# Top-2 expert layer: gated rows scatter-added onto the residual in the output, in place of separate rows and a combine stage

## The diff under test

The h2 rows are stored into the output tensor itself, and each image's x4 rows are added onto them by an accumulating DMA that GpSimd issues. The rows of m get 8 bytes more, which hold the token's two gates; routing stores them by one small transfer, and the gather brings them with the rows. For each slot VectorE picks the gate (by whether the slot is the token's first or second choice), divides by the weight scale, and multiplies product and bias by it. The scatter adds its rows onto the output, and skips the empty slots by a bound on the index; each scatter waits until the one before has landed, since both may add to one row. A gather waits for VectorE's read of the tile before, and not only for TensorE's. The scratch tensors of h2, x4 and expert rows, the residual sums and the combine stage are gone.

```diff
-    h2_dram = dram("h2_rows", [T, D], F32)
-    x4_dram = dram("x4_rows", [T, D], F32)
-    m_dram = dram("m_rows", [T, 2 * D], F16)
-    y_dram = dram("y_rows", [2 * T + NSLOT, D], F32)
+    GW = 4
+    m_dram = dram("m_rows", [T, 2 * D + GW], U16)
+    sums = out.rearrange("i s d -> (i s) d")
...
-    wts = sb("wts", [P, 2, NTL])
+    wts = sb("wts", [P, NTL, 2])
...
-            sp.dma_start(img(h2_dram)[i], h2).then_inc(h2_stored.sem, 16)
-
-        def store_x4(i):
-            x4_ready.wait(sp, i, 1)
-            sp.dma_start(img(x4_dram)[i], slot_of(i)).then_inc(x4_stored.sem, 16)
+            sp.dma_start(img(sums)[i], h2).then_inc(h2_stored.sem, 16)
...
-        for c in (h2_stored, x4_stored, mhl_stored):
+        sp.wait_ge(r_dve, ROUTE_GATES)
+        sp.dma_start(m_dram.rearrange("(j p) d -> p j d", p=P)[:, :, 2 * D:2 * D + GW], wts[:].bitcast(U16)).then_inc(gates_in, 16)
+        for c in (h2_stored, mhl_stored):
             c.wait(sp, B - 1, 1)
...
-        with sp.Fori(0, NRA) as j:
-            load_residual(j, res_a, 0)
-            rows_stored(j)
...
-        for k in range(CK):
-            load_rows(0, k)
-        with sp.Fori(0, NRA // (2 * CK)) as r:
-            for k in range(CK):
-                store_out(r, k, res_a, 0)
-                load_rows(r + 1, k)
-        for k in range(CK):
-            store_out(B // CK - 1, k, res_b, NRA)
-        sp.wait_ge(c_out, 16 * B)
+        with sp.Fori(0, NT) as j:
             y_out.wait(sp, j, 2)
             sp.sem_inc(y_free.sem, 1)
...
+        def add_x4(i):
+            x4_ready.wait(pool, i, 1)
+            h2_stored.wait(pool, i, 1)
+            pool.dma_start(img(sums)[i], slot_of(i), accum_op=ALU.add).then_inc(x4_stored.sem, 16)
+
         def image_round(i):
...
                 weights(i - 2, 2, w2hi, w2lo)
                 weights(i - 2, 3, w2hi, w2lo)
+            if is_image(i - 1):
+                add_x4(i - 1)
             if is_image(i + 5):
                 front_scales(i + 5)
...
         def gather(j):
-            xT_psum.wait_before(pool, j, 1)
+            xT_lo_ready.wait_before(pool, j, 1)
...
         def scatter(j):
             y_ready.wait(pool, j, 1)
+            y_free.wait_before(pool, j, 1)
...
-                g.indirect_dma_start(y_dram, bass.IndirectOffsetOnAxis(ap=sidx[:, t:t + 1], axis=0), ys[:, t, :], None).then_inc(y_out.sem, 16)
+                g.indirect_dma_start(sums, bass.IndirectOffsetOnAxis(ap=sidx[:, t:t + 1], axis=0), ys[:, t, :], None,
+                                     bounds_check=T - 1, oob_is_err=False, compute_op=ALU.add).then_inc(y_out.sem, 16)
...
+        pool.wait_ge(gates_in, 16)
         for j in range(3):
             gather(j)
-        res_done.open(pool)
-
-        def residual(j, region, first):
-            rows = region[:, bass.ds((j - first) * D, D)]
-            res_in.wait(pool, j, 2, alone=passed_pool)
-            g.tensor_tensor(rows, rows, res_h2, ALU.add).then_inc(res_done.sem, 1)
...
+        x4_stored.wait(pool, B - 1, 1)
+        with pool.Fori(0, NT - 3) as j:
             gather(j + 3)
             scatter(j)
...
+            two = xg[:, :, 2 * D:2 * D + GW].bitcast(F32)
+            v.tensor_tensor(gated, two, chosen[:, bass.ds(j * 4, 4)].rearrange("p (t k) -> p t k", k=2), ALU.mult).then_inc(gate_chain.sem, 1)
+            gate_chain.wait(dve, j, 1)
+            v.tensor_reduce(gates[:, bass.ds(j * 2, 2)], gated, AX.X, ALU.add).then_inc(gate_chain.sem, 1)
+            gate_chain.wait(dve, j, 2)
             v.tensor_copy(xT_lo.rearrange("p a b -> p (a b)"), py[:, 0:256].bitcast(BF16)).then_inc(xT_lo_ready.sem, 1)
 
         def rows_out(j, e):
+            bias = b2e[:, bass.ds(e * D, D)]
+            for t in range(2):
+                last = v.tensor_scalar(gbias[:, t, :], bias, gates[:, bass.ds(j * 2 + t, 1)], WS, ALU.mult, ALU.mult)
+            last.then_inc(bias_ready.sem, 1)
+            bias_ready.wait(dve, j, 1)
             down_done.wait(dve, j, 1)
             y_free.wait_before(dve, j, 1)
             for t in range(2):
-                last = v.scalar_tensor_tensor(ys[:, t, :], acc[:, 2 * t, :], 1.0 / WS, b2e[:, bass.ds(e * D, D)], ALU.mult, ALU.add)
+                last = v.scalar_tensor_tensor(ys[:, t, :], acc[:, 2 * t, :], gates[:, bass.ds(j * 2 + t, 1)], gbias[:, t, :], ALU.mult, ALU.add)
             y_ready.sig(last)
...
-        def combine(r, region, first):
-            for k in range(CK):
-                c_in[k].wait(dve, r, 2, alone=passed_dve)
-                for n in range(2):
-                    for t in range(NS):
-                        tile = r * (2 * CK) + (2 * k + t)
-                        o = region[:, bass.ds((tile - first) * D, D)]
-                        last = v.scalar_tensor_tensor(o, yb[k][n][:, t, :], wts[:, n, :][:, bass.ds(tile, 1)], o, ALU.mult, ALU.add)
```

More of the change, by code:

```diff
@@ L22 @@
 U32 = mybir.dt.uint32
+U16 = mybir.dt.uint16
 AX = mybir.AxisListType
@@ L285, in build @@
     at[0] = at_fixed + E * D + E * FC
-    xg = v3(wk(512).bitcast(F16), 2)
+    xg = v3(wk(2 * D + GW).bitcast(F16), 2)
+    chosen, gates = rt(2 * NCOL), rt(NCOL)
+    gated = v3(rt(4), 2)
+    gbias = v3(rt(512), 2)
     xT_hi = v3(wk(256).bitcast(F16), 2)
@@ L292, in build @@
     ys = v3(wk(512), 2)
[L294 to L300, removed]
     ident_bf = sb("ident_bf", [P, P], BF16)
@@ L373, in build @@
     src_ready, dst_ready = Count(sem("src_ready"), 1), Count(sem("dst_ready"), 1)
[L375 to L378, removed]
+    gates_in, gate_chain, bias_ready = sem("gates_in"), Count(sem("gate_chain"), 2), Count(sem("bias_ready"), 1)
+    ROUTE_GATES = 18
     ROUTE_MASKS = 15
@@ L449, in store_h2 @@
             h2_ready.wait(sp, i, 1)
-            sp.dma_start(img(h2_dram)[i], h2).then_inc(h2_stored.sem, 16)
-        def store_x4(i):
-            x4_ready.wait(sp, i, 1)
-            sp.dma_start(img(x4_dram)[i], slot_of(i)).then_inc(x4_stored.sem, 16)
+            sp.dma_start(img(sums)[i], h2).then_inc(h2_stored.sem, 16)
         def store_mhl(i):
             mhl_ready.wait(sp, i, 1)
-            sp.dma_start(img(m_dram)[i], mhl).then_inc(mhl_stored.sem, 16)
+            sp.dma_start(img(m_dram)[i][:, :, 0:2 * D], mhl.bitcast(U16)).then_inc(mhl_stored.sem, 16)
         def load_weights(c, n):
@@ L505, in image_round @@
                 store_mhl(c2)
-            if is_image(c1):
-                store_x4(c1)
             if is_image(n2):
@@ L515, in _ @@
             image_round(i)
-        for c in (*c_in, y_free, res_in):
-            c.open(sp)
+        y_free.open(sp)
         sp.wait_ge(img_done_pe, 1)
@@ L729, in gather @@
             for t in range(2):
-                g.indirect_dma_start(xg[:, t, :], None, m_dram, bass.IndirectOffsetOnAxis(ap=gidx[:, t:t + 1], axis=0)).then_inc(x_in.sem, 16)
+                g.indirect_dma_start(xg[:, t, :].bitcast(U16), None, m_dram, bass.IndirectOffsetOnAxis(ap=gidx[:, t:t + 1], axis=0)).then_inc(x_in.sem, 16)
         def scatter(j):
             y_ready.wait(pool, j, 1)
+            y_free.wait_before(pool, j, 1)
             g.tensor_copy(sidx[:], dst_idx[:, bass.ds(j * 2, 2)]).then_inc(dst_ready.sem, 1)
@@ L1003, in _ @@
         act.wait_ge(r_dve, ROUTE_MASKS)
-        s.activation(wts[:, 1, :], mx2, ACT.Exp).then_inc(r_act, 1)
+        s.activation(wts[:, :, 1], mx2, ACT.Exp).then_inc(r_act, 1)
         hot_rows.open(act)
@@ L1412, in _ @@
         dve.wait_ge(r_act, 1)
-        rstep(v.tensor_scalar(mx1, wts[:, 1, :], 1.0, None, ALU.add))
-        rstep(v.reciprocal(wts[:, 0, :], mx1))
-        rstep(v.tensor_tensor(wts[:, 1, :], wts[:, 1, :], wts[:, 0, :], ALU.mult))
+        rstep(v.tensor_scalar(mx1, wts[:, :, 1], 1.0, None, ALU.add))
+        rstep(v.reciprocal(wts[:, :, 0], mx1))
+        rstep(v.tensor_tensor(wts[:, :, 1], wts[:, :, 1], wts[:, :, 0], ALU.mult))
+        assert rsteps[0] == ROUTE_GATES
         dve.wait_ge(r_pe, 1)
@@ L1465, in _ @@
         dve.wait_ge(r_pe, 2)
+        second = chosen.rearrange("p (n k) -> p n k", k=2)
         rstep(v.scalar_tensor_tensor(tok, px[:, NCOL:2 * NCOL], float(P), minus_p, ALU.mult, ALU.add))
         rstep(v.tensor_tensor(tok, tok, px[:, 0:NCOL], ALU.add))
-        rstep(v.tensor_scalar(emp, tok, -0.5, None, ALU.is_lt))
-        rstep(v.tensor_tensor(emp, emp, slot_f, ALU.mult))
+        v.tensor_scalar(second[:, :, 1], tok, float(T), 1.0 / WS, ALU.is_ge, ALU.mult)
+        v.tensor_scalar(second[:, :, 0], tok, float(T), 1.0 / WS, ALU.is_lt, ALU.mult)
+        rstep(v.tensor_scalar(emp, tok, -0.5, 4.0 * T, ALU.is_lt, ALU.mult))
+        rstep(v.scalar_tensor_tensor(tok, second[:, :, 1], -float(T) * WS, tok, ALU.mult, ALU.add))
         rstep(v.tensor_tensor(dest, tok, emp, ALU.add))
-        rstep(v.tensor_copy(dst_idx[:], dest))
-        rstep(v.tensor_scalar(emp, tok, float(T), -float(T), ALU.is_ge, ALU.mult))
-        rstep(v.tensor_tensor(tok, tok, emp, ALU.add))
         rstep(v.tensor_scalar(tok, tok, 0.0, None, ALU.max))
```

(13 more changed lines are left out.)

## The program it belongs to

```python
h = tok(x)
h = h + attn(layernorm(h))             # this sum is h2
h = h + ffn(layernorm(h))              # ffn(x) has a residual of its own, below

def ffn(x):
    x = x + attention(layernorm(x, ln1)) @ Wo          # this sum is x4
    m = layernorm(x, ln2)
    probs = softmax(m @ Wg)                            # 8 experts
    wts, idx = top_k(probs, 2)
    wts = wts / sum(wts)                               # the two gates of a token
    ye = gelu(m @ W1[e] + b1[e]) @ W2[e] + b2[e]       # for each expert e
    return x + sum_k wts[:, k] * ye[idx[:, k]]
```

## The kernel as it stood

| what | value |
|---|---|
| time, median of 3 runs | 1184.43 us (1179.39 to 1184.86) |
| the profiled execution's own time | 1181.15 us |
| its span | 1179.4 us |
| TensorE busy | 983.1 us (83%) |
| VectorE busy | 715.9 us (61%) |
| GpSimd busy | 514.3 us (44%) |
| ScalarE busy | 502.6 us (43%) |
| moved by DMA | 92.64 MB, mean 79 GB/s |
| TensorE busy from 720 to 770 us | 50.00 of 50 us |
| TensorE busy from 1140 to 1180 us | 0.00 of 40 us |
| DMA share from 1140 to 1180 us | 0.93, 315 GB/s |

### Its profile

The page is one execution under the profiler, slowest core; times in us unless marked ns, Lnnn a source line. Parts: engine busy times, 40 slices in busy tenths (PEclk is TensorE's granted clock), DMA queues, the critical chain, the costliest instruction groups (busy, mean ns, idle before and its releaser), DMA issues.

```text
span 1179.4 us, 25482 instructions
## 1 busy us (share of the span) xinstructions
PE 983.1 (83%) x7915; PEld 722.2 (61%) x7916; DVE 715.9 (61%) x1761; ACT 502.6 (43%) x992; POOL 514.3 (44%) x656
## 2 busy tenths in 40 slices
PE   6966679999999999998762259999999999999920
PEld 5644444555555555555331149989989998998820
DVE  6974346777878877888833833544544554454337
ACT  3522235666667767666641123323323333332300
POOL 5121200144445554555565334556555555555310
PEclk9975687988989989999975569999999999999965
DMA  8000101222322222333324011121222222121139
GB/s 233 1 1 9 36 28 38 74 85 91 98 92 91 91 91 92 99 102 99 110 72 99 0 37 58 60 78 63 74 76 77 66 71 80 62 71 53 36 120 326
DMA packets 86543, 92.64 MB, mean 79 GB/s; under 512 B 18032, under 2 KB 76688, under 8 KB 86352
## 3 DMA queue, kind: packets, MB, share of 16 engines
q1 hardware_dynamic: 76736, 68.78, 18.6%
q0 software_dynamic: 8400, 22.32, 6.2%
q10 hardware_dynamic: 1344, 0.74, 0.2%
HBM read 51.70 MB, written 27.00 MB: 67 GB/s over the span
## 4 chain that ended last, share of the span: by engine, by line
PE 70%; DVE 14%; issue 5%; DMA 3%; POOL 3%; ACT 3%; SPq 1%; DVEq 0%; POOLq 0%; ACTq 0%
PE acc L1968 18%; PE big L1958 17%; PE big L1734 6%; PE acc L1793 5%; DVE work L1250 4%; PE py L1727 3%; PE py L1705 3%; PE acc L1705 2%; PE big L1610 2%; PE px L1675 2%; PE big L1617 2%; PE px L1683 1%; PE py L1805 1%; PE px L1667 1%; DMA expert_w<-in_x 1%
## 5 line engine op out<-in xcount | busy, mean ns | idle before, releaser
L1025 ACT ACTIVATE work<-big,work 128x256 f32<-128x256 f32 x312 | 122.1, 475 | 276.3 <-DVE work L1490 234.8
L1968 PE MATMUL acc<-expert_w,work 128*128 x1872 | 213.7, 275 | 4.9 <-DVE work L1490 4.9
L1958 PE MATMUL big<-work,expert_w 128*128 128x256 f16 x1872 | 214.4, 275 | 2.9 <-ACT work L1018 2.9
L1250 DVE TENSOR_REDUCE work<-big 128x4 f32<-128x1024 f32 x128 | 155.7, 1217 | 89.0 <-PE big L1734 88.9
L1958 PEld LDWEIGHTS big<-work,expert_w 128*128 x1872 | 184.6, 99 | 26.5 <-issue 3.4
L1968 PEld LDWEIGHTS acc<-expert_w,work 128*128 128x128 f16 x1872 | 183.1, 99 | 26.9 <-issue 5.2
L1501 DVE SCALAR_TENSOR_TENSOR work<-acc,work 128x256 f32<-128x256 f32 x78 | 29.5, 419 | 193.1 <-PE acc L1968 193.1
L1734 PE MATMUL big<-work 64*128 64x256 f16 x1024 | 106.6, 296 | 20.1 <-DVE work L1250 15.5
L737 POOL DMA_INDIRECT y_rows<-work,sidx x78 | 87.2, 1117 | 47.3 <-POOL sidx L734 33.7
L1490 DVE TENSOR_TENSOR work<-work 128x1024 bf16<-128x1024 f32 x78 | 101.0, 1295 | 2.7
L730 POOL DMA_INDIRECT work<-m_rows,gidx x78 | 77.2, 989 | 45.0 <-POOL gidx L727 33.2
(11 more groups left out here) (319 smaller groups left out, 1691.7 us busy)
## 6 DMA issues: line engine op xcount, KB each, us to landing
work<-in_L_ffn_W SPq DMA_DIRECT2D x64, 256.0 KB, 2.8
work<-expert_w SPq DMA_DIRECT2D x96, 128.0 KB, 2.1
work<-y_rows SPq DMA_DIRECT2D x32, 256.0 KB, 4.2
h_rows<-expert_w SPq DMA_DIRECT2D x16, 256.0 KB, 2.2
x_rows<-expert_w SPq DMA_DIRECT2D x16, 256.0 KB, 2.5
m_rows<-work SPq DMA_DIRECT2D x16, 256.0 KB, 2.2
mats<-h_rows SPq DMA_DIRECT2D x32, 128.0 KB, 2.2
expert_w<-in_x SPq DMA_DIRECT2D x3, 1024.0 KB, 17.2
```

Of the source, the lines that this page charges most:

```text
L1025: last = s.activation(hf[:, f, :], big[:, half, k * TT:(k + 1) * TT], ACT.Gelu_apprx_tanh, bias=b1e[:, bass.ds(e * FC + f, 1)], scale=1.0 ...
L1250: v.tensor_reduce(mx[:, :, :, u].rearrange("p c r -> p r c"), big[:, 0, :].rearrange("p (r c k) -> p r c k", r=2, c=NS), AX.X, ALU.max, ne ...
L1958: last = t_.matmul(dst, w[:, bass.ds(e * (NC * F) + (c * F + f * P), P)], x[:, c, :], start=(n == 0 and c == 0), stop=(n == 2 and c == NC ...
L1968: last = t_.matmul(acc[:, 2 * t, :], x[:, f, t * P:(t + 1) * P], w[:, bass.ds(e * (FC * D) + f * D, D)], start=(f == 0 and n == 0), stop=( ...
```

## On the chip

New time over old: 0.9677, so faster.

The changed kernel takes 1142.68 us (median of 4 runs, 1138.09 to 1150.62) against 1181.91 us of the kernel before in the same rounds: a ratio of 0.9677, 95% interval 0.9612 to 0.9743, so 3.2% faster.

The account below looks back on a forecast made before the run. TensorE's products were taken to pace the expert stage, with the combine stage as removable tail. From 1184.4 us, minus 40.5 for the tail, plus 3 given back, it forecast about 1147 us, between 1139 and 1158.

Parts of the forecast that it names:

- The main cause: End of the program: the combine stage behind the last scatter goes, so the program ends once the last scatter-add has landed.
- The tail's size: Behind the last scatter's landing: 1179.4 - 1138.9 = 40.5 us removed; reading rows in the last scatter-add gives back 1 to 3 us.
- The rest of the expert stage: Expert stage: TensorE keeps 10.93 us per tile, as new VectorE steps and the removed residual work lie beside the products.
- The start of the first tile: Ahead of the first tile's low half in the expert stage: the gate sum costs about 0.5 us.
- The store of the gates: Routing: storing 4096 pieces of 8 bytes is hidden, with gates ready at 645.08 us and routing ending at 686.07.
- The x4 rows added by GpSimd: Image rounds: one more accumulating transfer each, before GpSimd's idle time of 8.5 us; 0 to 3 us in all.
- The strongest way to end slower: Expert stage: chained scatters at 12.2 us replace the 10.93 us pace; 39 tiles cost 50 us, about 1197 us; slower 0.03.

## Afterwards

### Why the prediction was right

The forecast was 1147 us, between 1139 and 1158, and 1142.68 us was measured. It started from 1184.4 us, the median of three executions; with a fourth the median before is 1181.91 us, so 2.5 of the 4.3 us between forecast and measurement are the kernel before. The gain was forecast as 37.5 us and measured as 39.2, with an interval from 30.4 to 45.9. Point by point:

**The main cause.** The forecast said that the gain is the combine stage behind the last scatter, which runs while TensorE has nothing left to do. That holds. With the combine stage alone taken out of the kernel before, the residual loads and sums kept and the expert rows left out of the output, the ratio was 0.9673 (0.9652 to 0.9694), the same as that of the whole change, 0.9677 (0.9612 to 0.9743). From VectorE's last bias step to the end of the span it took 45.3 us before, 7.75 us after the change and 7.23 us with the combine alone removed.

**The tail's size.** The forecast took off 40.5 us, from the landing of the last scatter to the end of the span, and gave back 1 to 3 us for the addition in the last scatter; its sum took 3 us for all that is given back, 37.5 us net. Measured are 45.3 - 7.75 = 37.55 us. That it came so near is luck, as two errors cancel. First, the forecast let the program end with the landing. After the change the last scatter lands at 1146.5 us, but GpSimd's closing DRAIN instruction ends at 1148.4 us and the span at 1148.6 us, 2.1 us behind the landing. Before, this DRAIN ended at 1141.2 us, hidden under the combine stage. With the combine alone taken away and no addition anywhere, the span also ended 2.5 us behind the last landing. Second, the addition was priced too high. The last landing came 5.7 us behind the last bias step, where it took 4.8 us before (1138.87 - 1134.10): 0.9 us more, with a last tile whose slots are all past the bound after the change. The two make up the difference: 40.5 - 0.9 - 2.1 = 37.5 us. With scatters that write in place of adding, the last landing came 1.2 us sooner than with addition, but the tail was only 0.5 us shorter (7.27 us), as the span then ended 2.8 us behind the landing.

**The rest of the expert stage.** The forecast kept the pace at 10.93 us per tile, since VectorE's new steps and the residual work lie beside TensorE's products. That step missed by a little: the pace became 10.99 us. The new steps were not the reason: they still run, at the old pace, in a changed kernel that only gets some padding in SBUF. The longer rows and the new tiles had moved the turned rows, which the first products read, off a 64-byte boundary in SBUF; with 14 words of padding ahead of them the 48 products took 5.24 us again and not 5.31, and the stage 447.34 us and not 449.71. Some 2.4 us were lost there in the change as it was measured. The half of the step on residual work held: with the residual loads and sums removed from the kernel before, and with them the addition in the combine's first step, the tile stayed at 10.93 us and the time moved by 2.8 us, ratio 0.9973 (0.995 to 0.9996).

**The start of the first tile.** About 0.5 us was allowed for the sum that picks the first tile's gates on VectorE. From the end of routing to the first product with W1 it took 693.45 - 686.06 = 7.39 us before and 699.02 - 691.14 = 7.88 us after.

**The store of the gates.** The small transfer that writes them beside the rows of m was forecast as hidden in routing. It took 6.6 us to land within a routing stage of 49.57 us, which was no longer than before (49.98 us).

**The x4 rows added by GpSimd.** Allowed were 0 to 3 us in the image rounds. With these rows stored plainly by SyncE, and so left out of the output, the kernel took 1142.39 us, no difference that the runs can show. The image stage of the changed kernel's profile is 5.5 us longer than before, at a granted clock of 0.84 over the stage and not 0.85; two other profiles with the same transfers, at 0.85 and 0.86, end it at 635.90 and 634.11 us, against 636.08 us before. The Trainium skill ("DMA: Bandwidth & Descriptors", section "SWDGE vs HWDGE vs iDMA") states that an addition during a transfer can only be issued from GpSimd. No run tried it from SyncE, which had stored these rows before. Here its price is 1.26 us of GpSimd per round, ahead of waits for VectorE of up to 9.2 us.

**The strongest way to end slower** was that the scatters, each waiting for the one before, replace TensorE's pace. They don't. In the profile after, the rows of a tile are ready at 1008.40 us, GpSimd's second issue starts at 1012.05 us, and at a median of 3.9 us to landing the chain ends at about 1015.95 us, 7.6 of the 10.99 us that a tile has. That is the timeline of GpSimd and VectorE for this tile (start, busy time, [idle before]):

```profile
1007.52 0.88 DVE L1458 SCALAR_TENSOR_TENSOR work<-acc,work 128x256 f32<-128x256 f32 x2 [2.77 <-PE acc L1903]
...
1009.95 1.80 POOL L694 DMA_INDIRECT out<-work,sidx  x1 [0.91 <-POOL sidx L691]
...
1012.05 1.57 POOL L694 DMA_INDIRECT out<-work,sidx  x1 [0.30 <-issue]
```

The Trainium skill ("DMA: Bandwidth & Descriptors", section "Rules for kernel authors") says that an accumulating DMA reads its destination and writes it later with nothing held between, so that one must wait for the earlier DMA's semaphore. A kernel without that wait was not tried.

**What stays open.** How much of the 2.8 us without residual work is in the change too, and whether the x4 transfers cost 1 or 2 us, is below what the executions' spread lets one see. Why GpSimd's DRAIN ends when it does was not tested.

### What to carry to other kernels

A stage that runs behind the last product, on engines and queues that had slack all along, is worth its whole length: fold its work into the transfers that must be made anyway, and read the gain from the distance between the last product's result and the end of the span. Leave the program's own end in: behind the last landing it took 2.1 to 2.8 us where GpSimd had issued the last transfers, and 0.4 us before the change, where SyncE had: its wait for the last store ended at 1179.0 us, in a span of 1179.4. Work taken from an engine that had idle time in the paced stage is worth little by itself: here 0.3%. A scatter that adds has to be followed in order, so hold its chain, from rows ready to landing, against the pace of the stage before you build on it.

### What the runs showed of the hardware that was not expected

- 48 products whose moving operand begins 8 bytes past a multiple of 64 in SBUF took 5.31 us at a granted clock of 1.00, and 5.24 us when it begins at a multiple: 1.3%. The padding that did it also moved the hidden rows, which the products with W2 load as weights; these took 5.24 us at either place. Only this one offset was tried.
- A scatter of 128 rows of 1 KB that adds onto HBM took 3.9 us to landing where one that writes took 2.6 us, and the DMA engines' share went from 0.15 to 0.28 at the same 45 GB/s in the profile.
- A scatter whose rows all lie past its bound moves nothing, but its issue on GpSimd still took 1.54 us with addition, as long as one that moves rows (1.57 us), and 2.7 us to landing.
- The DRAIN with which GpSimd closes a program whose last transfers it issued took 5.2 to 5.7 us and ended 1.9 to 2.6 us after the last landing, in the three such kernels whose ends were read.
